# Attention and dense block on eight cores: the order of the first projections, and when two small loads are issued

**Profiler page.** How to read it: one execution, slowest core, us unless ns; L and a number is a source line. 1 busy time by engine, 2 the same in 40 slices (tenths; PEclk the granted TensorE clock), 3 DMA queues, 4 the chain that set the end, 5 groups by cost and what they waited for, 6 DMA issues and landing times.

```text
span 313.1 us, 5413 instructions; the slowest of 8 cores (307.0 to 313.1 us)
## 1 busy us (share of the span) xinstructions
PE 291.3 (93%) x2164; PEld 110.7 (35%) x2164; DVE 136.4 (44%) x304; ACT 254.6 (81%) x275; POOL 27.0 (9%) x42
## 2 busy tenths in 40 slices
PE   7697989999999999999999999999899999999993
PEld 6135323232322222322232333333235343344782
DVE  4246836575826623483347584100451401302730
ACT  2244789899999999999999999999998998984200
POOL 4001000000000000043015000100040011000200
PEclk9779599999999999999999999999999999999999
DMA  7999998494000000000000000000000000001011
GB/s 188 311 345 344 241 351 290 131 312 189 0 2 0 2 0 2 1 2 1 2 0 2 0 2 0 36 0 28 9 2 0 34 3 34 2 0 36 9 62 39
DMA packets 5703, 23.57 MB, mean 75 GB/s; under 512 B 1049, under 2 KB 1194, under 8 KB 4778
## 3 DMA queue, kind: packets, MB, share of 16 engines
q1 hardware_dynamic: 5368, 23.09, 22.5%
q10 hardware_dynamic: 306, 0.08, 0.1%
HBM read 21.07 MB, written 2.10 MB: 74 GB/s over the span
## 4 chain that ended last, share of the span: by engine, by line
PE 73%; ACT 13%; issue 5%; DMA 3%; DVE 3%; SPq 0%; DVEq 0%
PE ps L760 29%; ACT probs L417 13%; PE ps L742 13%; PE ps L650 12%; PE ps L818 4%; DMA xt<-x_t 3%; PE ps L634 2%; PE ps L615 2%; PE ps L503 2%; PE ps L558 1%; PE ps L472 1%; PE ps L452 1%; PE ps L616 1%; PE ps L617 1%; PE ps L601 1%
## 5 line engine op out<-in xcount | busy, mean ns | idle before, releaser
L417 ACT ACTIVATE probs<-ps 128x1024 f32<-128x1024 f32 x256 | 242.5, 1029 | 15.7 <-PE ps L742 13.7
L760 PE MATMUL ps<-probs,c_wide 128*32 128x512 f32 x1024 | 130.0, 604 | 0.3 <-DVE o_sb L1157 0.3
L742 PE MATMUL ps<-q_in,key_t 27*128 27x512 bf16 x512 | 51.0, 387 | 9.8 <-ACT probs L417 9.3
L742 PEld LDWEIGHTS ps<-q_in,key_t 27*128 27x128 bf16 x512 | 13.9, 91 | 80.7 <-issue 78.6
L650 PE MATMUL ps<-w_eff,y_t 128*128 128x512 f32 x144 | 39.5, 410 | 0.0
L760 PEld LDWEIGHTS ps<-probs,c_wide 128*32 128x32 f32 x1024 | 23.7, 109 | 42.8 <-issue 31.6
L1223 DVE SCALAR_TENSOR_TENSOR y<-ps,y_stat,y 128x512 f32<-128x512 f32 x8 | 6.0, 751 | 65.4 <-PE ps L650 58.0
L650 PEld LDWEIGHTS ps<-w_eff,y_t 128*128 128x128 f32 x144 | 25.3, 188 | 10.3 <-issue 5.1
L363 POOL TENSOR_TENSOR y<-y,ffn_bias 128x512 f32<-128x512 f32 x8 | 10.2, 1278 | 138.9 <-DVE yc L1194 138.9
L357 POOL TENSOR_TENSOR y<-y,attn_bias 128x512 f32<-128x512 f32 x8 | 11.9, 1512 | 111.9 <-DVE attn_bias L1135 111.9
L1144 DVE TENSOR_TENSOR w_in_t<-ps,w_in_t 128x512 f32<-128x512 f32 x16 | 11.0, 689 | 19.2 <-PE ps L617 19.2
(11 more groups left out here) (171 smaller groups left out, 207.4 us busy)
## 6 DMA issues: line engine op xcount, KB each, us to landing
xt<-x_t SPq DMA_DIRECT2D x6, 1024.0 KB, 19.5
w_in_t<-w_t SPq DMA_DIRECT2D x1, 4096.0 KB, 25.8
wo_sb<-wo SPq DMA_DIRECT2D x2, 2048.0 KB, 13.2
xt<-x_t SPq DMA_DIRECT2D x4, 512.0 KB, 7.7
y<-x_own SPq DMA_DIRECT2D x4, 512.0 KB, 12.8
out<-y SPq DMA_DIRECT2D x8, 256.0 KB, 2.2
attn_bias<-bo SPq DMA_DIRECT2D x1, 512.0 KB, 23.7
ffn_bias<-bias_ffn SPq DMA_DIRECT2D x1, 512.0 KB, 27.8
```

What stands on the lines that cost most here:

```text
L417: nc.scalar.activation(probs[:, step % PROBS, bass.ts(pair, 2 * N)], ps[:, bank:bank + 2, :].rearrange("p a n -> p (a n)"), ACT.Exp).then_ ...
L742: last = nc.tensor.matmul(ps[:, 2 * (i % SLOTS) + r % 2, :], key_t[rows, bass.ts(kt, P)], q_in[rows, 2 * p + hh, :], start=True, stop=True)
L760: last = nc.tensor.matmul(ps[32 * r:32 * r + 32, SUMS, :], c_wide[:, kt, at:at + 32], probs[:, n % PROBS, bass.ts(r, N)], start=(step % ST ...
```

**Timings so far.**

- time, median of 3 runs: 311.83 us (311.76 to 312.89)
- the profiled execution's own time: 314.87 us
- its span, on the slowest core: 313.1 us (all cores 307.0 to 313.1)
- TensorE matmul busy: 291.3 us, 93%
- ScalarE busy: 254.6 us, 81%
- VectorE busy: 136.4 us, 44%
- chain that ended last: PE 73%, ACT 13%, issue 5%, DMA 3%, DVE 3%

**Task.**

```
x = x + attn(layernorm(x))        # latents C_q (12 wide), C_kv (4 wide); 32 heads of 4; softmax over 2048 keys
x = x + ffn(layernorm(x))         # h @ W.T + bias + low-rank terms of 8 adapters
# attn: C_q = h @ Wq_d + bq_d; C_kv = h @ Wkv_d + bkv_d
#       q = (C_q @ W_qk + b_qk) as (b, s, 32, 4)
#       scores = q . C_kv / 2; out = softmax(scores) @ (C_kv @ Wv_u + bv_u); out @ Wo + bo
# x: (2, 2048, 1024) float32
```

**Modification.** Chunk 0: the squares of each piece of x are multiplied behind the columns of that piece, and those of the last two blocks in halves of 256 tokens over all four groups of rows. Chunk 1: its blocks 4 to 7 are multiplied behind the turn of the first keys, ScalarE squares them behind the copies of the queries, and TensorE multiplies these squares in step 0 of the attention. Two counts of `WARM_FIRST` change. VectorE splits the first queries ahead of taking the largest key. ScalarE issues the loads of `wqk_sb` and `down_bias` after its second square, in the other order.

```diff
-    WARM_FIRST = (16, 9, 6, 2, 6, 6)
+    WARM_FIRST = (16, 9, 6, 2, 0, 4)
...
             act.dma_start(w_lat[:, :, :], w_qkv.rearrange("p (k n) -> p k n", k=KB)).then_inc(down_in, 16)
-            act.dma_start(down_bias[:, 0:LAT], b_qkv.rearrange("(a n) -> a n", a=1).to_broadcast([P, LAT])).then_inc(bias_in, 16)
-            act.dma_start(wqk_sb[:, :], w_qk).then_inc(qk_in, 16)
             for k in range(0, KB, 2):
                 act.wait_ge(x_in[0][k // 2], 16)
                 nc.scalar.activation(sq[:, k, :], xt[:, 0, k, :], ACT.Square).then_inc(squared_act, 1)
-            act.wait_ge(first_down, 1)
-            for i in range(2):
+                if k == 2:
+                    act.dma_start(wqk_sb[:, :], w_qk).then_inc(qk_in, 16)
+                    act.dma_start(down_bias[:, 0:LAT], b_qkv.rearrange("(a n) -> a n", a=1).to_broadcast([P, LAT])).then_inc(bias_in, 16)
+            def square_second(i):
                 act.wait_ge(x_in[1][i], 16)
...
+            act.wait_ge(first_down, 1)
+            square_second(0)
...
             nc.scalar.activation(q_abs[:, 1:TT, :, :].rearrange("p t h l -> p (t h l)"), ps[:, 1, P:N], ACT.Abs).then_inc(q_read, 1)
+            square_second(1)
...
-            for k in range(KB):
+            def first_columns(k):
                 pe.wait_ge(x_in[0][k // 2], 16)
                 nc.tensor.matmul(ps[32 * (k % 4):32 * (k % 4) + 32, 0, :], w_down[:, k, :], xt[:, 0, k, :],
                                  start=(k < 4), stop=False)
-            for k in range(KB):
+            def first_squares(k, tile, cols):
...
-                last = nc.tensor.matmul(ps[32 * (k % 4):32 * (k % 4) + 32, 0, :], sq_sel[:, :], sq[:, k, :],
-                                        start=False, stop=(k >= 4))
+                return nc.tensor.matmul(ps[32 * tile:32 * tile + 32, 0, cols], sq_sel[:, :], sq[:, k, cols],
+                                        start=False, stop=(k >= 6))
+            for k in range(4):
+                first_columns(k)
+            for k in range(4):
+                first_squares(k, k, slice(0, N))
+            for k in (4, 5):
+                first_columns(k)
+            for k in (4, 5):
+                first_squares(k, k % 4, slice(0, N))
+            for k in (6, 7):
+                first_columns(k)
+            for k in (6, 7):
+                for part in range(2):
+                    last = first_squares(k, 2 * (k - 6) + part, bass.ts(part, N // 2))
             last.then_inc(first_down, 1)
...
             project_down(1, 0)
-            project_down(1, 1)
             second_squares(0)
...
             turn_key_parts(2).then_inc(first_turn, 1)
-            second_squares(1).then_inc(shared_full, 1)
+            project_down(1, 1)
             keep_warm(WARM_FIRST[5], 0)
...
             def beside(step):
+                if step == 0:
+                    second_squares(1).then_inc(shared_full, 1)
...
+            dve.wait_ge(q_ps, 1)
+            dve.wait_ge(q_read, 1)
+            ch = Chain()
+            split_queries(ch, 0, ps[:, 4, 0:P].rearrange("p (h l) -> p h l", l=L))
             dve.wait_ge(most_ps, 1)
-            ch = Chain()
-            ch.put(nc.vector.tensor_scalar(c_max[:, 0, :], ps[:, 6, 0:L], -1.0, None, ALU.mult))
-            dve.wait_ge(q_ps, 1)
-            dve.wait_ge(q_read, 1)
-            split_queries(ch, 0, ps[:, 4, 0:P].rearrange("p (h l) -> p h l", l=L))
+            ch.then(nc.vector.tensor_scalar(c_max[:, 0, :], ps[:, 6, 0:L], -1.0, None, ALU.mult))
             first_shift(ch, 0).then_inc(q_parts, 1)
```

More of the change, by code:

```diff
@@ L998, in _ @@
             nc.vector.tensor_reduce(c_most[:, 0:1], ps[0:L, 5, 0:P], AX.X, ALU.max).then_inc(most_ready, 1)
-            dve.wait_ge(most_ps, 1)
-            ch = Chain()
-            ch.put(nc.vector.tensor_scalar(c_max[:, 0, :], ps[:, 6, 0:L], -1.0, None, ALU.mult))
             dve.wait_ge(q_ps, 1)
             dve.wait_ge(q_read, 1)
+            ch = Chain()
             split_queries(ch, 0, ps[:, 4, 0:P].rearrange("p (h l) -> p h l", l=L))
+            dve.wait_ge(most_ps, 1)
+            ch.then(nc.vector.tensor_scalar(c_max[:, 0, :], ps[:, 6, 0:L], -1.0, None, ALU.mult))
             first_shift(ch, 0).then_inc(q_parts, 1)
```

**Predicted.** The start was taken as a chain to the first exponential, the attention behind it as bound by TensorE. Savings of 2.8 to 4.0 us plus 0.6, less 0.3, gave 3.1 to 4.3, hence 308.1 us, range 306.0 to 310.3.

**Outcome.** The edit cost 1.5% of the run time.

The changed kernel takes 317.13 us (median of 4 runs, 316.08 to 318.54) where the kernel before takes 311.79 beside it: a ratio of 1.0147, 95% interval 1.0117 to 1.0178. It is slower by 5.3 us, outside the predicted range and on the other side. The profiled execution took 316.58 us, with a span of 314.8 on its slowest core (311.8 to 314.8 over the eight).

What follows compares the result with a forecast made beforehand.

Steps and rivals of the forecast that it cites:

- the landing of the loads: Start of the kernel: wqk_sb, at its earlier 9.7 us, would land by 19 us, in time for the queries.
- The rival: Start: both small loads stand behind x, queries wait until 33 us instead of about 25; about 317 us; slower: 0.05.
- The squares behind the last piece of x: TensorE, chunk 0's start: fewer squares left behind x's last piece bring first_down earlier, saving 2.8 to 4.0 us.
- filling the gaps with work keeps the clock up: TensorE waiting for x: if work there keeps the clock up, first_down comes near 14.3 us, otherwise at about 15.5.
- The later queries: Before the first exponential: six dummy transposes (0.81 us) and two more go; with VectorE's query split nearly as long, 0.6 us.
- ScalarE's second square: ScalarE before the first exponential: half of 3.71 us, said to fit the 2.44 us it idles there.
- The attention passes the start on: Behind the start: attention is bound by TensorE and passes on the start's gain, 3.1 to 4.3 us in sum.
- The second chunk's squares in step 0: Attention step 0: squares moved to where TensorE waits for ScalarE anyway; 0.3 us taken off for the added work.

**Why the prediction was wrong.**

**The main cause.** The change has ScalarE issue the 8 KB load of the latents' bias at 8.5 to 9.7 us, behind that of the query weights (`wqk_sb`), where it was issued at 1.19 before. It then takes 12.8 to 14.8 us to land in place of 6.8 to 8.8, at 22 to 24 us on every core. The latents, which the faster start has ready for the bias at 19.1 us, wait for it: 4.06 us in the mean of the eight cores. TensorE stands idle for most of this, and behind that its granted clock is 0.50 to 0.54 from 23 to 28 us on every core, which stretches the way from the latents to the first exponential by another 2.4 us. With both loads issued early again and all the rest of the change kept, the kernel's ratio to the one before goes from 1.0147 to 0.9958.

**The step that failed: the landing of the loads.** The prediction had named the danger that the two small loads come late, with a time of 317 us, and left 5% for all slower outcomes. It called it off because the weights' load, at the 9.7 us it took before, would land by 19 us, in time. That is near what happened to that load: it landed at about 19.3 us on the slowest core, 18.3 to 21.2 over the eight. But it was made to stand for both. The bias is issued second, landed 3.4 us later (22.7), and is wanted earlier: it goes into the latents, and the weights are wanted only once the latents have been turned. The sum had no term for the load that is needed first. The change had also swapped the two: in the kernel before, the bias was issued first and landed ahead of the weights on seven of the eight cores, and in the changed kernel the weights were issued first and landed 2.6 to 5.1 us ahead of the bias on all eight. No run issued both late with the bias first, so what the place behind the other load cost, and what the later issue, is not separated. Nor was a duration from the first microseconds fit for a load issued at 8.7 us: in the kernel before the DMA share, the busy share of the 16 DMA engines, is 0.87 to 1.04 in the stretches from 5 to 34 us, against 0.63 up to 5. The Trainium skill, "DMA: Bandwidth & Descriptors", section "Issuing engines are not separate DMA queues", says that loads issued from different engines all run on the same 16 DMA engines. The trace agrees: with the DMA share at 0.99 from 18.3 to 23 us, 8 KB issued by ScalarE while x, issued by SyncE, streamed in took 14.0 us.

**Nor were the late weights harmless by themselves.** With the bias load put back early and the weights left late, the ratio was 1.0007, half a per cent above that with both early. The prediction asked only when the queries need the weights. But GpSimd scales the weights ahead of its work on the first keys, so on three cores that work began 1.6 to 1.8 us behind the addition of the bias in place of 0.35. In the changed kernel the still later bias hid this.

**The rival's mechanism was not quite the one that came.** The way to 317 us that the prediction named had the queries wait until 33 us for the weights. In fact the latents waited until 23, and over half as much again (2.4 us beside 4.06) was lost through the clock. That the two ways came to the same time, 317 us, is chance. With 28 dummy transposes in the wait the clock from 23 to 28 us was 1.00 on five cores and 0.69 to 0.85 on three, the wait stayed, and the ratio went from 1.0147 to 1.0096.

**The squares behind the last piece of x: right in kind, too large in size.** They were to save 2.8 to 4.0 us. This was read on the slowest core of the profile, the one core whose clock stood at 0.50 throughout from 13 to 18.3 us; one other was at 0.70 and the six others at 1.00. VectorE's wait for TensorE ahead of copying the first bank, in the kernel before, on core 0 (one of the six) and on the slowest, core 3:

```profile
14.86 0.69 DVE L985 COPY down_part<-ps 128x512 f32<-128x512 f32 x1 [2.14 <-PE ps L472]
...
18.32 0.69 DVE L985 COPY down_part<-ps 128x512 f32<-128x512 f32 x1 [4.71 <-PE ps L472]
```

The wait was 2.14 us on all six. In the changed kernel it is 0.86 to 2.87, and with both loads early 0.86 on all eight cores. Against that last value the saving is 1.3 us on most cores and 3.9 on the slowest one: the size was right for the core it was read on. The forecast that filling the gaps with work keeps the clock up held with early loads, where it is 1.00 from 8 to 18.3 us on all eight cores; in the changed kernel two cores were at 0.66 from 8 to 13 us, and all were at 1.00 from 13 to 18.3.

**The later queries: right at full clock.** Some 0.6 us were expected from the six dummy transposes less and the second chunk's columns in the place of its squares. At full clock the way from the bias addition to the first exponential is 6.92 us before and 6.30 with early loads, 0.62 less. In the mean over all cores it is 7.30 and 6.79, 0.51 less: on three cores of either kernel the way is longer, 7.11 to 9.43 us before and 7.53 to 7.68 with early loads, where these cores show a clock of 0.73 to 0.81 from 23 to 28 us. ScalarE's second square did fit ahead of the first exponential.

**The attention passes the start on: right, and against the forecast it did so with a loss.** Span less first exponential is 281.5 us before, 281.1 after and 281.3 with early loads. The second chunk's squares in step 0 cost nothing that shows, where 0.3 us were set down.

So without the moved loads the change would have been worth about 1.3 + 0.6 = 1.9 us on most cores at full clock, and the kernel with early loads gained 1.4 (311.58 against 312.99). The predicted gain of 3.7 us was about two to two and a half times that even with every load in time.

**What to carry to other kernels.**

A small load that sits on the start's path is better issued ahead of the bulk stream, as here, than among it. When its issue is moved, list every load that moves, where each is first read, what stands behind that reader on its engine, and which load is read first: here the earliest reader set the price. Shortening a chain brings the deadlines of all its side inputs forward, so a load must be held against the new chain's time. And a saving that is read on the slowest core of one profile may be that core's alone: look at the same wait on the other seven before it goes into the sum.

**What the runs showed of the hardware that had not been expected.**

An 8 KB load took 6.8 to 8.8 us to land when it was issued first of two at 1.19 us, and 12.8 to 14.8 when it was issued second of two at 8.5 to 9.7 us, amid the bulk traffic. TensorE's wait cost more behind it: on the slowest core TensorE was busy for 0.00 us from 18.3 to 23 us, and the granted clock was then 0.50 from 23 to 28 and 0.53 to 33, although it was busy 4.86 and 4.87 of those five microseconds. With 3.28 us of dummy transposes in a wait of the same kind (4.59 us, core 3) the clock there stayed at 1.00.

Left open is how the half per cent that the late weights alone cost divides between the keys' and queries' waits for them and the half clock, on the slowest core above all, where no wait for the weights shows.
